# Order of the work between the last attention unit and the expert loop: half a gate group, gates and normalised rows moved ahead

## The diff under test

The eight loads of the last unit's divisors are halved: four stay on SyncE, four go to ScalarE's queue behind its weight copies. The store of block 0's routing weights is issued ahead of the wait for the reciprocals' store. `unused` moves from the second residual to the first. VectorE takes both gated products and one weight split ahead of the first residual, the division ahead of block 1's statistics, and block 1's normalised rows ahead of the last four weight splits. TensorE does the gate half of the fourth gate group ahead of the last projection, and the up half behind it.

```diff
@@ -267,7 +267,15 @@
                 eng.dma_start(qs[32 * r:32 * r + 32, i::4, n].bitcast(F32),
                               src[32 * i:32 * i + 32, :, :].bitcast(F32)).then_inc(qs_in[h][part], 16)
 
-    def sync(sp, load_weights, load_rest):
+    def divisor_loads(eng, u, js):
+
+        for j in js:
+            for k in range(2):
+                eng.dma_start(outputs(u)[32 * j + HD * k:32 * j + HD * (k + 1), :, :].rearrange("p g n -> p (g n)"),
+                              rden_d[j:j + 1, 2 * k * HALF:2 * (k + 1) * HALF].broadcast_to([HD, 2 * HALF]))\
+                    .then_inc(rden_in, 16)
+
+    def sync(sp, load_weights, load_rest, store_routing):
         for dst, src in ((cst[:], t["cst"][:, 0:NKEPT]), (raw[:, 1, 0:2 * P], t["cst"][:, NKEPT:NKEPT + 2 * P])):
             sp.dma_start(dst, src).then_inc(w_in, 16)
         sp.dma_start(x1[:, 0:TU, :], t["x"][0][:, 0:TU, :]).then_inc(x_first, 16)
@@ -319,7 +327,7 @@
             sp.dma_start(ks[0:96, 2 * g:2 * g + 2, :].bitcast(F32), km[:, 2 * g:2 * g + 2, 0:PAIR].bitcast(F32))\
                 .then_inc(ks_in[g], 16)
 
-        def divisors(u, h, new_keys=None):
+        def divisors(u, h, new_keys=None, last=False):
 
             kept = raws[h]
 
@@ -333,12 +341,10 @@
                 keys_out(new_keys)
             sp.wait_ge(rden_s, u + 1)
             sp.dma_start(rden_d.rearrange("j (p n) -> (j p) n", p=32), dent[:]).then_inc(rden_out, 16)
+            if last:
+                store_routing()
             sp.wait_ge(rden_out, 16 * (u + 1))
-            for j in range(4):
-                for k in range(2):
-                    sp.dma_start(outputs(u)[32 * j + HD * k:32 * j + HD * (k + 1), :, :].rearrange("p g n -> p (g n)"),
-                                 rden_d[j:j + 1, 2 * k * HALF:2 * (k + 1) * HALF].broadcast_to([HD, 2 * HALF]))\
-                        .then_inc(rden_in, 16)
+            divisor_loads(sp, u, range(2) if last else range(4))
             if new_keys is not None:
                 keys_in(new_keys)
 
@@ -392,7 +398,7 @@
         for i in range(2, B):
             x_load(i)
         batches(sp, unit)
-        divisors(2 * B - 1, 1)
+        divisors(2 * B - 1, 1, last=True)
 
     def gpsimd(pool, prepare):
         nc.gpsimd.memset(va[:], 0.0).then_inc(pool_set, 1)
@@ -626,6 +632,12 @@
             m_row(0, 0, stk)
         batches(act, unit)
         raw_out(2 * B - 1, 1, 3)
+
+        def last_divisors():
+            act.wait_ge(rden_out, 16 * 2 * B)
+            divisor_loads(act, 2 * B - 1, range(2, 4))
+
+        return last_divisors
 
     def vector(dve, prepare):
         dve.wait_ge(pool_set, 4)
@@ -857,8 +869,9 @@
             for pr in range(2):
                 residual(B - 1, 0, pr, NW0 + Y_USE[1] + pr)
 
+            unused(Y_USE[0], B, 0)
+
         def second_half():
-            unused(Y_USE[0], B, 0)
             for pr in range(2):
                 residual(B - 1, 1, pr, NW0 + Y_USE[0] + pr)
 
@@ -1217,12 +1230,15 @@
             for e in chosen:
                 sp.dma_start(wx[:, e, :], t["wx"][:, e, :]).then_inc(w_in[e], 16)
 
-        attend_sync(sp, load_weights, lambda: load_experts(range(NE1 // 2, NE1)))
-
-        def weights_out(n, first=False):
+        def weights_store(n):
 
             sp.wait_ge(cwt_s, n + 1)
-            sp.dma_start(cwt_d[n % 2].rearrange("e (t q) -> (e t) q", q=P), cwt).then_inc(cwt_out, 16)
+            sp.dma_start(cwt_d[n % 2], cwt).then_inc(cwt_out, 16)
+
+        attend_sync(sp, load_weights, lambda: load_experts(range(NE1 // 2, NE1)), lambda: weights_store(0))
+
+        def weights_load(n, first=False):
+
             sp.wait_ge(cwt_out, 16 * (n + 1))
             for e in range(E):
                 if not (first and e < RC):
@@ -1232,7 +1248,9 @@
                     .then_inc(cwb_in[e % RC], 16)
 
         for n in range(NBLK):
-            weights_out(n, n == 0)
+            if n > 0:
+                weights_store(n)
+            weights_load(n, n == 0)
             if n > 0:
                 sp.wait_ge(fin_s, 2 * n)
                 sp.dma_start(out[n - 1], x1[:, (n - 1) * TB:n * TB, :]).then_inc(out_s, 16)
@@ -1323,13 +1341,14 @@
             if i == 19:
                 scores(0)
 
-        attend_scalar(act, prepare)
+        last_divisors = attend_scalar(act, prepare)
         scores_done(act)
         for e in range(NOWN, NE1):
             act.wait_ge(w_in[e], 16)
             nc.scalar.copy(wxh[:, e, :], wx[:, e, :]).then_inc(w_hi, 1)
             if e in (4, 6):
                 silu(0, (e - 4) // 2)
+        last_divisors()
         turns(act, item)
 
     @block.vector
@@ -1459,7 +1478,7 @@
                 weights_in(n + 1)
             if not last and e == NE1 - 1:
                 norm_stats(n + 2)
-            if ahead and e == 0:
+            if ahead and e == 0 and not (isinstance(k, int) and k == 0 and i == 0):
                 normalised(n + 1)
             if ahead and e in (1, 2):
                 x_lo(n + 1, slot, (e - 1,))
@@ -1520,20 +1539,21 @@
         dve.sem_inc(h_done, R)
         routing(0, 0)
         routing(0, 1)
-        weights_lo(3)
         reciprocals_second()
         weights_in(0)
         gated(0, 0)
+        gated(0, 1)
+        weights_lo(3)
+        residual_first()
         weights_lo(4)
-        residual_first()
-        gated(0, 1)
+        divide_second()
         norm_stats(1)
-        divide_second()
-        for e in range(5, NE1):
-            weights_lo(e)
         weighted(0, 0)
         weighted(0, 1)
         residual_second()
+        normalised(1)
+        for e in range(5, NE1):
+            weights_lo(e)
         turns(dve, item)
         residual(NBLK - 1)
 
@@ -1577,12 +1597,14 @@
             pe.wait_ge(route, NROUTE * (n + 1))
             nc.tensor.transpose(PM[0:E * TB, 0:P], cw[:].rearrange("p e t -> p (e t)"), ident).then_inc(ct_ps, 1)
 
-        def gate_up(k, i):
+        def gate_up(k, i, parts=range(2)):
             m = PER * k + i
             u, e = divmod(i % PER, NE1)
-            pe.wait_ge(gu_free, m + 1)
-            pe.wait_ge(w_lo, e + 1)
-            for o, out_ in ((0, PG[i % RG]), (C * I, PU[i % RG])):
+            if 0 in parts:
+                pe.wait_ge(gu_free, m + 1)
+                pe.wait_ge(w_lo, e + 1)
+            for part in parts:
+                o, out_ = ((0, PG[i % RG]), (C * I, PU[i % RG]))[part]
                 first = True
                 for c in range(C):
                     w = slice(o + c * I, o + (c + 1) * I)
@@ -1590,7 +1612,8 @@
                         last = nc.tensor.matmul(out_[:], wa[:, e, w], xa[:, u, c, :], start=first,
                                                 stop=(c == C - 1 and wa is wxh and xa is xh))
                         first = False
-            last.then_inc(gu_ps, 1)
+            if 1 in parts:
+                last.then_inc(gu_ps, 1)
 
         def down(k, i):
             m = PER * k + i
@@ -1657,8 +1680,9 @@
         weights_T(0)
         attend_first()
         gate_up(0, 2)
+        gate_up(0, 3, (0,))
         attend_finish()
-        gate_up(0, 3)
+        gate_up(0, 3, (1,))
         residual_done(pe)
         turns(pe, item)
```

## What the kernel has to compute

```python
x = x + tanh(g_xattn) * xattn(ctx, ctx, layernorm(x))   # 16 heads of 16; softmax; out @ Wo.T
h = layernorm(x).reshape(-1, 256)                       # 4096 rows
scores = sigmoid(h @ gate_w.T)                          # 8 experts: 2 of 4 groups kept, then 4 of 8
cw = ...                                                # chosen scores, normalised, times 2.5
g = einsum("nh,ehi->eni", h, Wg)
u = einsum("nh,ehi->eni", h, Wu)
y = einsum("eni,eih->enh", silu(g) * u, Wd)
out = einsum("enh,ne->nh", y, cw) + shared_mlp(h)
x = x + tanh(g_ffn) * out
```

## Where the time went without the edit

| | |
|---|---|
| median of 3 runs | 659.81 us (657.97 to 660.2) |
| the profiled execution | 660.77 us, span 659.0 us |
| TensorE matmuls busy | 582.8 us (88%) |
| VectorE busy | 420.6 us (64%) |
| ScalarE busy | 290.7 us (44%) |
| GpSimd busy | 197.3 us (30%) |
| TensorE idle between the third gate group and the last projection | 5.46 us |
| TensorE busy from 400 to 650 us | 250.00 us of 250 |

### Its profile

The page is one execution under the profiler, slowest core; times in us unless marked ns, Lnnn a source line. Parts: engine busy times, 40 slices in busy tenths (PEclk is TensorE's granted clock), DMA queues, the critical chain, the costliest instruction groups (busy, mean ns, idle before and its releaser), DMA issues. The chain is left out here.

```text
span 659.0 us, 10489 instructions
## 1 busy us (share of the span) xinstructions
PE 582.8 (88%) x3232; PEld 457.9 (69%) x3232; DVE 420.6 (64%) x872; ACT 290.7 (44%) x549; POOL 197.3 (30%) x187
## 2 busy tenths in 40 slices
PE   3637888889869896988969999999999999999997
PEld 3526655556546664654658888888888888888886
DVE  5497658764887659655755757657475674756454
ACT  3444596446844494637604234242243423334222
POOL 4183035300560036100022432323233242342333
PEclk9777998899999899979979999999999999999999
DMA  5882425333442526272221220212203122031220
GB/s 172 182 223 75 109 59 146 71 98 85 109 106 72 126 50 158 45 244 55 50 101 33 71 81 11 97 64 81 80 0 106 54 81 80 1 112 48 88 75 32
DMA packets 43585, 58.13 MB, mean 88 GB/s; under 512 B 8448, under 2 KB 25856, under 8 KB 43520
## 3 DMA queue, kind: packets, MB, share of 16 engines
q1 hardware_dynamic: 42592, 56.16, 31.1%
q10 hardware_dynamic: 960, 1.57, 1.0%
HBM read 33.13 MB, written 6.11 MB: 60 GB/s over the span
## 5 line engine op out<-in xcount | busy, mean ns | idle before, releaser
L1257 POOL TENSOR_TENSOR hl<-sg,hh 128x512 fp32r<-128x512 f32 x72 | 93.6, 1301 | 219.2 <-ACT hh L1302 219.2
L581 ACT ACTIVATE ex<-sT 128x512 f32<-128x512 f32 (+1 forms) x160 | 92.5, 593 | 95.6 <-PE sT L998 74.3
L1296 ACT ACTIVATE sg<-pg 128x512 f32<-128x512 f32 x72 | 43.1, 598 | 181.6 <-PE pu L1590 181.5
L1605 PE MATMUL py<-split,hh 128*128 128x256 f32 x576 | 113.9, 282 | 0.0
L683 DVE TENSOR_REDUCE mx<-smax 128x2 f32<-128x308 f32 x187 | 81.5, 473 | 32.6 <-PE smax L953 31.5
L1605 PEld LDWEIGHTS py<-split,hh 128*128 128x128 f32 x576 | 93.4, 189 | 3.4 <-POOL hl L1257 0.3
L1590 PE MATMUL pu<-x2h,split 128*128 128x512 f32 x288 | 90.6, 396 | 0.0
L1590 PE MATMUL pg<-x2h,split 128*128 128x512 f32 x288 | 90.3, 395 | 0.0
L1605 PE MATMUL py<-split,hl 128*128 128x256 f32 x288 | 80.7, 282 | 0.0
L1590 PEld LDWEIGHTS pu<-x2h,split 128*128 128x128 f32 x288 | 54.1, 188 | 13.1
L1435 DVE TENSOR_TENSOR sg<-cwb,sg 128x512 f32<-128x512 f32 x64 | 56.9, 890 | 9.4 <-DMA cwb<-cwt_d 6.8
(11 more groups left out here) (163 smaller groups left out, 962.7 us busy)
## 6 DMA issues: line engine op xcount, KB each, us to landing
cwb<-cwt_d SPq DMA_DIRECT2D x64, 256.0 KB, 3.4
qs<-qh SPq DMA_DIRECT2D x56, 128.0 KB, 2.5
ks<-km SPq DMA_DIRECT2D x16, 231.0 KB, 3.4
qs<-ql SPq DMA_DIRECT2D x28, 128.0 KB, 2.6
at<-rden_d SPq DMA_DIRECT2D x56, 64.0 KB, 2.3
out<-x SPq DMA_DIRECT2D x7, 512.0 KB, 4.4
wx<-in_wx SPq DMA_DIRECT2D x9, 384.0 KB, 7.0
x<-in_x SPq DMA_DIRECT2D x3, 1024.0 KB, 13.5
```

What stands on the lines that cost most here:

```text
L581: nc.scalar.activation(ex[:, g % 2, i % 5, q0:HALF], ST[i % 2][:, q0:HALF], ACT.Exp).then_inc(exp_s, 1)
L1257: nc.gpsimd.tensor_tensor(hl[:, i % R, :], sg[:, i % R, :], hh[:, i % R, :], ALU.subtract).then_inc(hl_done, 1)
L1296: nc.scalar.activation(sg[:, i % R, :], PG[i % RG][:], ACT.Silu).then_inc(sg_s, 1)
L1605: return nc.tensor.matmul(PY[j // 2][:, (j % 2) * D:(j % 2 + 1) * D], ha[:, i % R, j * P:(j + 1) * P], wa[:, e, 2 * C * I:XW], start=first ...
```

## Measured

Run time stayed within half a per cent, down by 0.41%.

| | us |
|---|---|
| kernel before, 20 runs | median 659.9 (656.65 to 663.8) |
| changed kernel, 20 runs | median 656.95 (655.33 to 660.67) |
| ratio | 0.9959, 95% interval 0.9944 to 0.9974 |
| profiled execution of the changed kernel | 656.54, span 654.7 |

The change makes the kernel 0.4% faster: 3.0 us by the medians, where 6.4 us were forecast.

What follows compares the result with a forecast made beforehand. TensorE sets the end behind the last attention unit, idling there for VectorE's queue: 5.5 + 2.7 = 8.2 us won, less 1.8 us for the x_lo stall, net 6.4; 659.8 - 6.4 = 653.4 us, range 651.0 to 657.0.

Steps and rivals of the forecast that it cites:

- The release: Ahead of the last projection: moved before the weight splits in VectorE's program, it ends TensorE's 5.5 us idle time.
- The two terms: At the last projection: 5.5 us of TensorE idle time and 2.7 us of low clock both go, 8.2 us.
- The forecast's 2.7: Last projection: sixteen matmuls fill 6.3 us at clock 0.52, against 3.62 us at full clock before; 2.7 us saved.
- The divisor loads: Last attention unit: eight loads, 3.57 us to issue, halved over two queues; the last lands some 1.7 us earlier, near 329.
- VectorE's chain: Residual near 335.4, rows 1.4 us, four splits 3.6 us, x_lo near 341.1; TensorE stalls 1.5 to 2 us.
- the forecast's 331.0: End of the half gate group ahead of the last projection: 1.4 us from 329.6, with the division done near 330.5.
- The low clock: Last projection at granted clock 0.52: goes with the idle time, 2.7 us; none was charged behind the later x_lo stall.
- Half a gate group ahead of the projection: TensorE, after the third gate group: 1.4 us of work, 329.6 to 331.0, while the division finishes near 330.5.
- The forecast's strongest way to a slower kernel: ScalarE issues its divisor loads late, TensorE idles twice, half clock through downs: gives back some 8 us, near 662; slower 0.03.

## Afterwards

### Why the direction was right and the size was not

**The release: right.** The forecast said that TensorE's 5.5 us of idle time ahead of the last projection came from a release standing behind weight splits in VectorE's program, and that moving it ahead would end that and the low clock of the projection. That is the main cause of the faster kernel: TensorE no longer waits for VectorE's queue, and the projection no longer runs at low clock. In the trace of the changed kernel the idle time ahead of the projection is 0.95 us in place of 5.46, and the projection's matmuls take 3.72 us at full clock in place of 6.66. The two terms, 5.5 + 2.7 = 8.2 us in the forecast, measured 4.5 + 2.9 = 7.4 us. (The forecast's 2.7 compared 6.3 us, counted to the start of the next gate matmul, with a row of 3.62 us; counted alike, the first half's projection takes 3.3 us. Behind the first residual the release stood behind four splits, 3.56 us from 331.83, and not five.) In the kernel before, with this line alone moved, the span behind the first gate matmul fell from 341.88 to 336.41 us, 5.5 us; the whole change, which contains that line, brought it to 338.52 us, 3.4 us. With everything but this line changed it was 339.55 us, and those 2.3 us too came from a release reached 1.1 us sooner and 1.3 us less in the projection.

These are landmarks of one trace for each kernel. The times of all executions do not rank the three: the moved line alone has the ratio 0.9952 (interval 0.9931 to 0.9974, a gain of 1.7 to 4.6 us), the whole change 0.9959 (0.9944 to 0.9974), everything but the line 0.9956 (0.9923 to 0.9990). The 5.5 us of the line alone lie outside its interval, so that size is not confirmed.

**The divisor loads: wrong.** The forecast had the last load land 1.7 us earlier because two queues issue the eight in half the time. The division started 13.50 us after the first gate matmul before and 13.51 us now. Issue was not the limit: from one queue each load landed 2.2 us after its issue (the median), from two 3.1 and 3.5 us, and from the first issue to the division 5.3 us passed either way. Holding the routing weights' broadcasts back until the divisors had landed left the division at 13.50 us, so it was not they. The Trainium skill, page "DMA: Bandwidth & Descriptors", section "Issuing engines are not separate DMA queues", says that loads from several engines run on the same 16 DMA engines and that a second issuing engine saves sequencer time only; the trace agrees, with 5.3 us both times. What sets the 5.3 us stays open. This is where 1.0 us of idle time in front of the projection comes from, and it starts everything behind it later.

**VectorE's chain: the step that failed most.** The forecast had this as a term, a wait of 1.5 to 2 us of TensorE for `x_lo`, the low part of block 1's rows that VectorE takes out of the PSUM bank and that frees it for block 1's second transposes, and it measured 1.9 us, so its size was right; a wait of 0.5 us for block 1's normalised rows came on top. But the whole chain ended later than forecast: the fifth gate group started 26.97 us after the first gate matmul and not 342.0 - 317.12 = 24.9. The four normalising instructions make 1.4 us of this: they took 2.78 us where the forecast took 1.4 from a row in which GpSimd was idle. The new order puts them beside GpSimd's two subtractions (334.86 to 337.45 us), and two of them took 832 and 1383 ns instead of 0.4 us. With those subtractions left out the four took 1.38 us and the fifth group started 1.75 us sooner. The Trainium skill, page "SBUF — State Buffer", section "Who interferes with whom", names this: tensor_scalar can enter a mode in which it takes the port pair that VectorE shares with GpSimd, and whoever comes second blocks until the other's instruction ends; the trace agrees in that each of the two held instructions ended within 0.2 us of the end of a subtraction (336.30 and 336.15, 337.62 and 337.45 us) and none was held longer than one subtraction of 1300 ns. The other part is the loads that did not land earlier: the projection began 14.86 us after the first gate matmul, where the forecast's 331.0 means 13.9. (These two make 2.4 us; the forecast's other durations were some 0.3 us too long.)

**The low clock: right about where it goes, missed where it comes back.** The forecast charged the stall for x_lo at 1.5 to 2 us and put the low clock behind it at nothing. Behind it the granted clock was 0.51 for 3.5 us, and from the fifth to the sixth gate group 6.46 us passed in place of 5.41 us; and from the second transposes to the fifth group 0.77 us in place of 0.59 us: some 1.2 us in all. With two splits moved into VectorE's idle time ahead of the division, that stall fell from 1.93 to 0.18 us, the clock stayed full, and the span behind the first gate matmul fell by 2.9 us, nearly all that the forecast had and the result lacks. Here the times agree: that kernel's ratio to before is 0.9903 (0.9871 to 0.9936), clear of the whole change's.

The sum, then: 7.4 us won, less 2.4 us of new waits, less 1.2 us of low clock, is 3.8 us, where the span behind the first gate matmul shows 3.4 us; the other 0.4 us are mostly the two gaps of some 0.25 us ahead of the first `down` matmuls and of block 1's first transposes. Forecast were 8.2 less 1.8, 6.4 us. So of the 3.0 us that are missing, 1.0 us is idle time that the loads left, 1.2 us low clock put at nothing, and the rest the second wait and the gaps.

**The other parts of the change.** Half a gate group ahead of the projection brings nothing: with it undone, the span behind the first gate matmul was 337.09 us against 338.52 us (ratio to before 0.9922, interval 0.9894 to 0.9951, which overlaps the whole change's). It fills idle time that is not on the chain from the divisor loads through VectorE. The normalised rows ahead of the splits put the four splits, 3.56 us, between those rows and x_lo, where the kernel with the release alone hid them beside the projection. The forecast's strongest way to a slower kernel, TensorE idling twice in short order and the low clock over the whole stretch behind, came true in part: one stretch of 3.5 us.

What stays open: why the low clock came behind the whole change's stall and not elsewhere, and how much the moved line gives alone over many executions. Each kernel has one profile, and the pattern is told below, not explained.

### What to carry to other kernels

When TensorE waits for another engine's queue and not for its data, look for the release that stands behind unrelated work in that engine's program, and time that one move alone first: here it gave more in its trace, and no less in the times, than moving it along with the work around it. Before work is put on an engine's path, list what the engine will do between the last outside arrival and the result that is awaited: work that the awaited result does not need belongs into idle time ahead of the arrival (two splits there brought 2.9 us by the landmarks). And an instruction's duration is only good for the place where it was measured; see what GpSimd runs beside it in the new one.

### What the runs showed of the hardware

- The low clock did not follow the longest single wait alone. In the changed kernel TensorE waited 0.95, 0.48 and 1.93 us and then got 0.51 for 3.5 us; with the routing weights' broadcasts held back it waited 0.94, 0.46 and 1.92 us and got 0.53 for 3.6 us. With the half group undone it waited 2.17 and 1.53 us and kept 1.00, and with the release alone, 2.36 and 0.42 us and kept 1.00. Behind the two longest waits it fell: after 5.46 us in the kernel before, to 0.52, and after 2.92 us with all but the release, where the sixteen matmuls took 5.38 us at a mean of 0.69:

```profile
334.48:339.90 5.42, 5.42 (x17) 4.45 (x18) 1.81 (x4) 1.62 (x3) 4.31 (x4) 0.69 0.36 97
```

- Eight 64 KB loads took 5.3 us from the first issue to the division, whether one queue issued them in 3.6 us or two in 1.8 us.
- Two VectorE instructions of 0.4 us were stretched to 832 and 1383 ns by two GpSimd subtractions of about 1300 ns beside them; without the subtractions none was.
